# Graph network on one core: a third distance in the stride-5 copy, a coded seventh tile, 106 rows of 2006 edges

**Profile.** One profiled execution on the slowest core, in us unless ns is written; L12 is line 12 of the kernel. 1 busy time (PEld: TensorE's weight loads), 2 busy tenths in 40 slices (PEclk: granted clock), 3 DMA queues, 4 the chain that ended last, 5 costly groups with the idle time before them and its releaser, 6 DMA issues.

```text
span 3140.3 us, 30406 instructions
## 1 busy us (share of the span) xinstructions
PE 2438.0 (78%) x10684; PEld 1934.0 (62%) x10684; DVE 1698.4 (54%) x3171; ACT 451.1 (14%) x1311; POOL 1861.0 (59%) x1967
## 2 busy tenths in 40 slices
PE   0058006988989888889888969988888888888888
PEld 0057005766767666667666738866666666666666
DVE  2999994444444444444444835644444444444458
ACT  5774005000000000000001930000000000000027
POOL 2000006777777777777774077777777777777730
PEclk9557558999999999999999969999999999999999
DMA  6284006777777777777774989877777777777768
GB/s 205 89 278 150 0 0 211 237 237 237 237 237 238 237 238 238 237 237 238 238 238 147 328 283 301 286 238 237 237 236 236 237 235 238 237 237 236 238 193 259
DMA packets 265073, 698.57 MB, mean 222 GB/s; under 512 B 38894, under 2 KB 129658, under 8 KB 264914
## 3 DMA queue, kind: packets, MB, share of 16 engines
q0 software_dynamic: 162432, 575.20, 57.2%
q1 hardware_dynamic: 102482, 121.33, 11.8%
HBM read 603.70 MB, written 92.69 MB: 222 GB/s over the span
## 4 chain that ended last, share of the span: by engine, by line
PE 43%; DMA 25%; DVE 14%; POOL 11%; issue 5%; ACT 1%; SPq 0%; DVEq 0%; POOLq 0%; ACTq 0%
PE agg_ps L648 35%; DMA rows<-node_rows,src_all 22%; POOL rows L566 10%; DVE work L1015 5%; DVE work L1016 5%; PE mm_ps L772 3%; PE mm_ps L690 3%; PE mm_ps L694 2%; DMA rows<-in_x 1%; ACT acc L882 1%; DMA work<-in_src 1%; DVE work L1420 1%; DVE acc L1426 0%; PE tr_ps L673 0%; DVE rows L1054 0%
## 5 line engine op out<-in xcount | busy, mean ns | idle before, releaser
L566 POOL DMA_INDIRECT rows<-node_rows,src_all x1944 | 1839.2, 946 | 1127.8 <-issue 434.0
L648 PE MATMUL agg_ps<-rows,work 128*128 128x257 f32 (+1 forms) x7776 | 1843.6, 391 | 314.2 <-DMA rows<-node_rows,src_all 310.4
L648 PEld LDWEIGHTS agg_ps<-rows,work 128*128 128x128 f32 x7776 | 1445.8, 192 | 691.4 <-DMA rows<-node_rows,src_all 270.7
L1259 DVE SCALAR_TENSOR_TENSOR acc<-agg_ps,in_first,acc 128x256 f32 (+1 forms) x234 | 113.4, 485 | 1293.4 <-PE agg_ps L648 1293.4
L838 ACT ACTIVATE bn_root<-bn_var 128x2 f32<-128x2 f32 x3 | 0.6, 200 | 2346.2 <-DVE bn_var L1188 2346.2
L1215 DVE TENSOR_TENSOR work<-code_all,lane_ps 128x1280 f32<-128x1280 f32 x216 | 319.0, 1477 | 1.1 <-issue 1.1
L1221 DVE TENSOR_TENSOR work<-lane_all,lane_ps 128x512 f32<-128x512 f32 (+1 forms) x414 | 238.0, 614 | 0.0
L690 PE MATMUL mm_ps<-sum_major,w_a 128*128 128x256 f32 x784 | 198.5, 386 | 2.1 <-DVE sum_major L1274 1.3
L772 PE MATMUL mm_ps<-w_b,work 128*128 128x256 f32 x784 | 176.3, 387 | 24.9 <-ACT work L894 16.5
L772 PEld LDWEIGHTS mm_ps<-w_b,work 128*128 128x128 f32 x784 | 140.2, 193 | 60.9 <-ACT work L894 28.1
L894 ACT ACTIVATE work<-acc,bn_shift,bn_scale 128x128 f32<-128x128 f32 x392 | 166.2, 485 | 12.8 <-PE mm_ps L772 9.7
(11 more groups left out here) (230 smaller groups left out, 1300.0 us busy)
## 6 DMA issues: line engine op xcount, KB each, us to landing
node_rows<-acc SPq DMA_DIRECT2D x141, 260.0 KB, 4.5
rows<-node_rows,src_all POOLq DMA_INDIRECT x1944, 4.2
node_rows<-acc SPq DMA_DIRECT2D x27, 910.0 KB, 4.1
node_rows<-acc SPq DMA_DIRECT2D x126, 130.0 KB, 3.6
acc<-in_x SPq DMA_DIRECT2D x13, 896.0 KB, 10.9
rows<-in_x SPq DMA_DIRECT2D x13, 896.0 KB, 7.1
out<-acc SPq DMA_DIRECT2D x13, 896.0 KB
acc<-in_x SPq DMA_DIRECT2D x1, 768.0 KB
```

The costliest lines, as they stand in the source:

```text
L566: pool.indirect_dma_start(tile_rows(k, 0, ROWS_OF[t] * DP), None, tables[layer][0:NPOS if layer and g < TWICE and t >= LAST_PAIRED else TA ...
L648: mm = pe.matmul(bank[:, 0:width], hot[:, unit * P:(unit + 1) * P], tile_rows(k, row, width), start=(start and n == 0), stop=(stop and n = ...
L1259: dve.scalar_tensor_tensor(to, agg_ps[g % 2][:, 0:width], lanes[:, g:g + 1], to, ALU.mult, ALU.add).then_inc(sums_added, 1)
```

**Old kernel.**

- runs, median of 3: 3145.35 us (3143.22 to 3146.12)
- profiled execution, its own time: 3142.1 us
- its span, first to last instruction: 3140.3 us
- mean granted TensorE clock: 0.923
- busy: PE, PEld, DVE, ACT, POOL: 78%, 62%, 54%, 14%, 59%
- walk of layer 0, first to last gather's start: 475.37 to 1692.85 us
- walk of layer 1, first to last gather's start: 1807.72 to 3022.05 us
- bytes moved: 698.57 MB, mean 222 GB/s

**Computes.**

```python
h = relu(layernorm(x))
h = batchnorm(h, g0, b0)
for W1, b1, g, bt, W2, b2 in two layers:          # _gin_conv
    agg = segment_sum(h[src], dst, num_segments=12500)
    h = relu(batchnorm((h + agg) @ W1 + b1, g, bt))
    h = relu(h @ W2 + b2)
return x + h
```

**Patch.**

- `LR` goes from 1968 to 2006, so `NR` from 108 to 106 and the last row from 1924 to 1870 edges.
- Sources 15 places apart share an index: they stand three rows apart in the stride-5 copy. Tile 3 (the fourth) fetches 3 rows for an index, not 2, and has two coded units, so a visit has 19 products, and 21 table rows for an index place and not 20.
- Two edges with the same source need only one table row between them. Such pairs may now also stand in tile 6 (`SAME_ROW`, the seventh), which fetches 1 row; the second lane is added to its matrix (`add_same_row`). Classes, keys and slot bounds change with that (`PAIR`, `NEXT_ROW`, `key_of`).
- `place` makes all coded units in one operation of 12 x 128 columns; the separate one for the sixth is gone. `hot_begun` counts twice in a full visit, and the addition for tile 6 comes last.
- The edge pieces are 96, 9 and 1 rows.

```diff
-LR = 1968
+LR = 2006
...
-ROWS_OF = [4, 4, 3, 2, 2, 2, 1, 1, 1]
+ROWS_OF = [4, 4, 3, 3, 2, 2, 1, 1, 1]
...
-PAIRED = {0: (2, 3), 1: (2, 3), 2: (1, 2), 4: (0, 1), 5: (0, 1), 3: (1,)}
-CODED = list(PAIRED)
+PAIRED = {0: (2, 3), 1: (2, 3), 2: (1, 2), 4: (0, 1), 5: (0, 1), 3: (1, 2)}
+SAME_ROW = 6
+CODED = list(PAIRED) + [SAME_ROW]
...
-UNITS = 18
+UNITS = 19
...
-        EDGE_PIECES = ((0, 64), (64, NR - 1 - 64), (NR - 1, 1))
+        EDGE_PIECES = ((0, 96), (96, NR - 1 - 96), (NR - 1, 1))
...
             step(dve.tensor_scalar(a, keys, 5.0, None, ALU.is_le))
             step(dve.scalar_tensor_tensor(temps[3], keys, 4.0, keys, ALU.is_ge, ALU.mult))
+            step(dve.tensor_scalar(second, keys, 1.0, 0.5 * (PAIR + 3 - NEXT_ROW), ALU.is_equal, ALU.mult))
             after()
             step(dve.scalar_tensor_tensor(b, keys, 8.0, a, ALU.is_equal, ALU.max))
+            step(dve.scalar_tensor_tensor(temps[3], keys, 15.0, temps[3], ALU.is_ge, ALU.add))
             after()
             step(dve.scalar_tensor_tensor(a, keys, 10.0, b, ALU.is_equal, ALU.max))
-            after()
-            step(dve.scalar_tensor_tensor(a, keys, 12.0, a, ALU.is_equal, ALU.max))
+            step(dve.tensor_tensor(temps[3], temps[3], second, ALU.add))
+            after()
+            step(dve.scalar_tensor_tensor(b, keys, 12.0, a, ALU.is_equal, ALU.max))
+            after()
+            step(dve.scalar_tensor_tensor(a, keys, 15.0, b, ALU.is_equal, ALU.max))
...
             step(dve.tensor_scalar(single, class_ints, float(SINGLE), 8.0, ALU.is_equal, ALU.mult))
+            step(dve.scalar_tensor_tensor(apart, class_ints, float(NEXT_ROW), apart, ALU.is_equal, ALU.add))
...
+                n = len(PAIRED)
+                dve.tensor_tensor(hot[:, 0:2 * n * P].rearrange("p (j f) -> p j f", f=2 * P),
+                                  codes[:, 0:n].unsqueeze(2).to_broadcast([P, n, 2 * P]),
+                                  lane_ps[:, 0:2 * P].unsqueeze(1).to_broadcast([P, n, 2 * P]),
                                   ALU.is_equal).then_inc(hot_begun, 1)
-                dve.tensor_scalar(hot[:, 10 * P:11 * P], lane_ps[:, 0:P], codes[:, 5:6], None, ALU.is_equal)
...
+                if full:
+                    begin_singles(hot, lanes)
+                dve.wait_ge(hot_begun, rows_begun(layer, g))
                 for t in (4, 5):
                     both = hot[:, HOT_AT[t] * P:(HOT_AT[t] + 1) * P]
                     ins = dve.scalar_tensor_tensor(both, lane_ps[:, 0:P], lanes[:, t:t + 1], both, ALU.is_equal, ALU.add)
+                if full:
+                    ins = add_same_row(hot, codes)
                 ins.then_inc(onehot_ready, 1)
...
+            def add_same_row(hot, codes):
+                both = hot[:, FIRST_AT[SAME_ROW] * P:(FIRST_AT[SAME_ROW] + 1) * P]
+                n = CODED.index(SAME_ROW)
+                return dve.scalar_tensor_tensor(both, lane_ps[:, 0:P], codes[:, n:n + 1], both, ALU.is_equal, ALU.add)
```

More of the change, by code:

```diff
@@ L147 @@
 QUARTER = 64
-assert TWICE % 2 == 0 and BLOCKS_REACHED[TWICE - 1] <= STORED_FIRST * CH and LAST_PAIRED == min(set(range(T)) - set(CODED))
+assert TWICE % 2 == 0 and BLOCKS_REACHED[TWICE - 1] <= STORED_FIRST * CH and LAST_CODED == min(set(range(T)) - set(CODED))
 assert NB % (2 * CH) == 0 and TAIL < LR and NR < P and RAW % AT_ONCE == 0
@@ L1106, in _ @@
             after()
[L1107 to L1110, removed]
+            step(dve.scalar_tensor_tensor(apart, class_ints, 10.0, apart, ALU.is_ge, ALU.add))
+            fifths = keys[:, paired]
+            step(dve.tensor_scalar(fifths, place_ints[:, paired], -float(UP + 2), 1.0 / 5, ALU.add, ALU.mult))
+            rest_ints, quarter_ints = key_ints[:, SORT // 2:SORT // 2 + LAST_PAIRED * P], other_ints[:, paired]
             after()
-            step(dve.scalar_tensor_tensor(apart, class_ints, 14.0, apart, ALU.is_ge, ALU.add))
+            step(dve.scalar_tensor_tensor(apart, class_ints, 13.0, apart, ALU.is_ge, ALU.add))
             step(dve.tensor_scalar(fifths, fifths, WHOLE, None, ALU.add))
-            step(dve.tensor_scalar(rest_ints, place_ints[:, coded], 3, None, ALU.bitwise_and))
-            step(dve.tensor_scalar(quarter_ints, place_ints[:, coded], 2, None, ALU.logical_shift_right))
+            step(dve.tensor_scalar(rest_ints, place_ints[:, paired], 3, None, ALU.bitwise_and))
+            step(dve.tensor_scalar(quarter_ints, place_ints[:, paired], 2, None, ALU.logical_shift_right))
             after()
-            single = other[:, SORT // 2:SORT // 2 + LAST_PAIRED * P]
+            single = other[:, SORT // 2:SORT // 2 + LAST_CODED * P]
             step(dve.tensor_scalar(single, class_ints, float(SINGLE), 8.0, ALU.is_equal, ALU.mult))
+            step(dve.scalar_tensor_tensor(apart, class_ints, float(NEXT_ROW), apart, ALU.is_equal, ALU.add))
             step(dve.tensor_scalar(fifths, fifths, -WHOLE, None, ALU.add))
-            fourth_row = temps[0][:, coded]
+            fourth_row = temps[0][:, paired]
             step(dve.scalar_tensor_tensor(fourth_row, rest_ints, float(NPOS // 4), quarter_ints, ALU.mult, ALU.add))
@@ L1208, in shift_of_h, with rows_begun @@
                 dve.tensor_copy(shift_row[:, :], set_ps[0:1, 0:D]).then_inc(setup_done, 1)
+            def rows_begun(layer, g):
+                if layer == 0:
+                    return 2 * (g + 1)
+                return 2 * NR + TWICE + min(g + 1, TWICE) + 2 * max(g + 1 - TWICE, 0)
             def place(layer, g):
                 hot = hots[g % 2]
+                full = len(tiles_of(layer, g)) == T
                 codes = code_all[:, g * len(CODED):(g + 1) * len(CODED)]
                 lanes = lane_all[:, g * T:(g + 1) * T]
-                dve.tensor_tensor(hot[:, 0:10 * P].rearrange("p (j f) -> p j f", f=2 * P),
-                                  codes[:, 0:5].unsqueeze(2).to_broadcast([P, 5, 2 * P]),
-                                  lane_ps[:, 0:2 * P].unsqueeze(1).to_broadcast([P, 5, 2 * P]),
+                n = len(PAIRED)
+                dve.tensor_tensor(hot[:, 0:2 * n * P].rearrange("p (j f) -> p j f", f=2 * P),
+                                  codes[:, 0:n].unsqueeze(2).to_broadcast([P, n, 2 * P]),
+                                  lane_ps[:, 0:2 * P].unsqueeze(1).to_broadcast([P, n, 2 * P]),
                                   ALU.is_equal).then_inc(hot_begun, 1)
-                dve.tensor_scalar(hot[:, 10 * P:11 * P], lane_ps[:, 0:P], codes[:, 5:6], None, ALU.is_equal)
[L1220 to L1225, removed]
+                dve.tensor_tensor(hot[:, 12 * P:16 * P].rearrange("p (j f) -> p j f", f=P),
+                                  lanes[:, 0:4].unsqueeze(2).to_broadcast([P, 4, P]),
+                                  lane_ps[:, 0:P].unsqueeze(1).to_broadcast([P, 4, P]),
+                                  ALU.is_equal)
+                if full:
+                    begin_singles(hot, lanes)
+                dve.wait_ge(hot_begun, rows_begun(layer, g))
                 for t in (4, 5):
```

60 lines of the change are left out of this document (34 added, 26 removed).

**Effect.** Change in run time: -1.7%.

The changed kernel takes 3089.41 us (median of 4 runs, 3089.35 to 3093.17), the kernel before 3145.73 on the same chip (4 runs, 3143.22 to 3146.4). The ratio is 0.9825, 95% interval 0.9808 to 0.9842: 56 us less. The prediction was 3091.6 us, range 3084 to 3105, faster by over 0.2%. The profiled execution took 3089.35 us, its span is 3087.5 (before 3140.3), so 52.8 less: the profiled execution of the kernel before, at 3142.1 us, was faster than its four runs.

What follows compares the result with a forecast made beforehand. POOL, issuing gathers 1.25 us apart, was taken to bound the walk, with a chain of load, casts and DVE before it. Terms: -45.0 + 1.25 + 1.0 + 1.3 + 10.7 - 23 = -53.75 us, giving 3091.6 us, range 3084 to 3105.

Steps and rivals of the forecast that it cites:

- Fewer gathers: Both layers' walks: 36 gathers fewer at POOL's beat of 1.251 us, nothing added for wider gathers, -45.0 us.
- PE's nineteenth product at nothing: PE in the walk: 19 matmuls a visit, not 18, cost nothing as long as POOL doesn't wait for a ring slot.
- (a): Start of layer 0's walk: POOL's wait for a ring slot comes at gather 32, one beat earlier, +1.25 us.
- (b): Layer 1's first 18 visits to tiles 0 to 5: PE lags 7.8 us by the end, cushion about eaten up, +1.0 us.
- (c): Last visit of each layer, which is PE's: one product more, +1.3 us for both layers (0.9 to 1.8).
- DVE in the walk: DVE making matrices during the walk: a net 0.3 to 0.4 us more a visit, hidden under 6 us of waiting.
- DVE before the walk: DVE's chain before the first gather: four added operations between the sorts and wider ones after, +10.7 us (10 to 12).
- The load: Edge load before POOL's first cast: the one-engine tail of 43-row pieces goes, -23 us (gain 20.4 to 25.0).
- the load's gain came: Rival, 6%: x or an issue holds the casts to the old time, so the load's gain doesn't come; 3114.6 us.
- PE did not take the pace: Rival, 8%: in the walk PE sets the pace, its cushion gone or landings later; 3101 us.
- the bytes did not bound: Rival, 3%: the DMA engines bound the walk and POOL's beat only mirrors it; +57 us, 3202 us.
- the plan fits the graph: Rival, 1%: a row of edges fails a slot bound and both layers take the general path, many times slower.

Runs made afterwards that it cites:

- e5: The changed kernel with its fifth tile (tile 4) fetching 3 table rows for an index, not 2, products the same: 3092.77 us, ratio 0.9824.
- e6: The changed kernel without tile 8 in every visit, so eight gathers and 18 products: 2834.95 us (one run).
- e4: The changed kernel without the second coded product of tile 3, so without the nineteenth product: 3096.03 us, ratio 0.9831.
- e7: The changed kernel with the last product of tile 3 made twice, so 20 products in a visit: 3094.25 us (one run), ratio 0.9830.
- e3: The changed kernel with edge pieces of 97, 8 and 1 rows, not 96, 9 and 1: 3150.7 us (one run), ratio 1.0006.
- e8: The changed kernel with the last product of tile 3 made four times, so 22 products in a visit: 3134.01 us (one run), ratio 0.9956.

**Why the prediction was right.**

1. *Fewer gathers, -45.0 us.* Right in its mechanism and size. The two walks lost 21.0 and 22.2 us, 44.3 with the 1.1 of the longer first wait added back, for 45.0. The step "so I add nothing for width" held for a 3-row tile, and for a second one in e5; e6 shows the price of a gather from the other side.
2. *PE's nineteenth product at nothing.* Right: e4 gets nothing back. (a) The first wait, forecast one beat longer, is 1.1 us longer, at gather 32 as the ring's arithmetic said. (b) For the visits of tiles 0 to 5 I took 1.0 us, and it was 0: the cushion held, but with less than one product to spare, as e7 shows by losing 4.0 us. (c) For the two ends I took 1.3 us. From the last gather's start to DVE's first add of the last row it was 7.8 and 5.2 us before and is 8.3 and 5.8 now: 1.1 together.
3. *DVE in the walk, hidden.* Right: its large operation takes 1.744 us (forecast 1.77), and it still waits 5.6 us a visit for PE.
4. *DVE before the walk, +10.7 us.* Measured 10.0 and 9.3 in the two profiles of the change against the first of the kernel before (434.45 us), 11.0 and 10.3 against the second (433.48 us). The four operations were 7.9 and not 8.1; whether the rest was oversized, the scatter doesn't let one tell.
5. *The load, -23 us.* Measured 24.0 in the change (23.2 between the second profiles), 24.4 alone and 23.6 undone. The value lay between my two ends and nearer the one where the nine rows spread; the estimate by the rule of the Trainium skill (DMA: Bandwidth & Descriptors, Why a DMA increments its semaphore by 16 and not by 1) was -25. The reason I wrote, that 96 rows spread as 64 did, is true, but only because of their divisors: 97 did not (e3).

The rivals: the load's gain came; PE did not take the pace; the bytes did not bound; the plan fits the graph. What I got wrong is small: the profile's busy share of PE overstated its need by 0.3 us a visit, which made e8's expectation too dear and, I think, my cushion in 2b too thin, since I had read 71.98 us of 72 as "it just kept up". The DMA share in the visits of tiles 0 to 5 was 0.92, where I had said near 0.95. The sum came within 1 us of the spans, and the medians fell by 56.3 us where it said 53.75. The closeness is partly luck: in the first profiles the load and DVE came out 1.0 and 0.7 us better than forecast and the stall of 1.0 us did not come, while 2.7 us of scatter at the end, which I had not counted, stand against them.

**What to carry to other kernels.**

Look for the engine with a fixed beat before looking for the fullest one: here POOL was busy for 76% in the full visits, PE for 93%, and yet it was PE that had the slack. When a change moves work from that engine to others, list each place where the others' cushion is thinnest, and price it by a run with one unit of work more. Choose the number of rows of a DMA by its divisors; a tail at one sixteenth of the DMA share is the sign of a bad one.

**What the runs showed of the hardware.**

- Two loads of 97 rows of 8 KB went through one DMA engine at 27 GB/s, and the cast behind them came 54 us later than behind 96 rows (e3). A window with a share of 0.06, a sixteenth, gives it away.
- An indirect gather of 128 indices cost POOL 0.946 + 0.30 us for 1, 2, 3 or 4 table rows of 1040 B, with the DMA engines at shares from 0.74 to 0.92. What the 0.30 us are made of, the profile doesn't say, and other numbers of indices were not run.
- Eighteen products kept up in a visit of 10.0 us with PE "busy" for 98% of the time (e6), and 22 only just failed in one of 11.25 (e8). Worked out from e8, a PE at 93% had 1.1 us in hand in a visit, not 0.8.
- The last phase, with x reloaded while the output is stored, differed by 4.5 us (88.7 and 93.2) between two profiles of one kernel; walks of 1200 us repeated within 1 us there, and within some 2 us over all runs.
